# Graph attention kernel: LAG 6, ten ScalarE steps in a turn, and the masks around them in step order

### What does this kernel compute?

```python
h  = jnp.maximum(_layernorm(x, axis=-1), 0.0)          # x: 8192 x 64
Wh = h @ W;  We = entity_embs @ W
scores = (Wh @ a1)[:, None] + (We @ a2)[None, :]       # 8192 x 8192
e = jnp.where(scores > 0, scores, 0.2 * scores)
e = jnp.where(adj > 0, e, -9e15)                       # adj: 8192 x 8192 int32
attention = jax.nn.softmax(e, axis=1)
out = x + elu(attention @ entity_embs + h)
```

### What does the change do?

`LAG` goes from 4 to 6, and `steps_by` takes its maximum over the whole number: steps that a turn leaves over are issued at two to a chunk in the next turn, where before they all came with its first chunk and none with its second. In groups of 8 tiles ten steps go to ScalarE, where it was nine (six groups); in the first group of 4 tiles it is 14, where it was 15. Around a ScalarE step s+3, TensorE writes the masks of s+3 first and those of s+4 second, and both readers wait for their own step's masks. GpSimd's closing operations move to other steps.

```diff
-    LAG = 4
+    LAG = 6
-    ON_ACT = {8: tuple(range(5, 54, 6)), 4: tuple(range(5, 64, 4))}
+    ON_ACT = {8: (7, 13, 19, 23, 29, 35, 39, 45, 51, 55), 4: tuple(range(7, 60, 4))}
...
-            return 0 if g == 0 else NJ * (g - 1) + max(0, (q + 1 - first_chunk[g]) * NJ // (NC * SIZES[g]) - LAG)
+            return 0 if g == 0 else max(0, NJ * (g - 1) + (q + 1 - first_chunk[g]) * NJ // (NC * SIZES[g]) - LAG)
...
-        def masks_by(s):
-
-            return s + 2 if swapped(s) else s if s > 0 and swapped(s - 1) else s + 1
...
-            PLACES = {4: 0, 8: 1, 12: 2, 16: 3, 20: 4, 28: 5, 36: 6, 40: 7, 44: 8, 48: 9, 52: 10}
+            PLACES = {6: 0, 10: 1, 14: 2, 18: 3, 22: 4, 26: 5, 38: 6, 42: 7, 46: 8, 50: 9, 54: 10}
...
-                    act.wait_ge(masked, masks_by(s))
+                    act.wait_ge(masked, s + 1)
...
-                dve.wait_ge(masked, masks_by(s))
+                dve.wait_ge(masked, s + 1)
...
                 if s + 3 < NS and swapped(s + 3):
+                    mask_step(s + 3)
                     mask_step(s + 4)
-                    mask_step(s + 3)
```

### What does the profiler show before the change?

One profiled execution on the slowest core, in us unless ns is written; L12 is line 12 of the kernel. 1 busy time (PEld: TensorE's weight loads), 2 busy tenths in 40 slices (PEclk: granted clock), 3 DMA queues, 4 the chain that ended last, 5 costly groups with the idle time before them and its releaser, 6 DMA issues.

```text
span 1315.6 us, 21620 instructions
## 1 busy us (share of the span) xinstructions
PE 1105.0 (84%) x8683; PEld 455.4 (35%) x8683; DVE 1210.1 (92%) x1162; ACT 1080.5 (82%) x1108; POOL 347.9 (26%) x244
## 2 busy tenths in 40 slices
PE   2517777999899997999899997989899998888897
PEld 1512222433334332433334332433333333333342
DVE  6899998999999999999999999999999998999674
ACT  5858897888888988888888988888888988787575
POOL 0011111112011211222021211222011213889587
PEclk9757888999999999999999999999999999999899
DMA  9589886766566665666576665766566664330000
GB/s 255 224 320 347 306 309 227 254 224 238 206 241 224 242 249 196 239 234 227 215 255 225 234 248 208 248 231 228 206 243 237 223 249 154 129 129 12 5 2 16
DMA packets 55028, 278.24 MB, mean 211 GB/s; under 512 B 21136, under 2 KB 21136, under 8 KB 22160
## 3 DMA queue, kind: packets, MB, share of 16 engines
q1 hardware_dynamic: 53616, 272.66, 58.5%
q0 software_dynamic: 1312, 4.20, 1.0%
HBM read 274.74 MB, written 2.10 MB: 210 GB/s over the span
## 4 chain that ended last, share of the span: by engine, by line
PE 36%; DVE 26%; ACT 19%; issue 16%; POOL 1%; DMA 1%; DVEq 0%; SPq 0%; ACTq 0%; POOLq 0%
PE acc L927 17%; DVE dump L719 14%; DVE weights L765 10%; ACT weights L504 8%; PE masked_ps L908 8%; PE dens L962 7%; ACT codes L490 6%; ACT shifts L548 1%; ACT weights L500 1%; PE aux L980 1%; PE dens L943 1%; PE masked_ps L891 1%; PE aux L875 1%; ACT codes L458 1%; DMA adj_buf<-in_adj 1%
## 5 line engine op out<-in xcount | busy, mean ns | idle before, releaser
L765 DVE SCALAR_TENSOR_TENSOR weights<-u_rows,v_cols,masked_ps 128x1024 f32<-128x1024 f32 (+1 forms) x507 | 569.9, 1156 | 66.0 <-PE masked_ps L908 58.8
L719 DVE CUSTOM_DVE_ANT_0 dump<-s_rows,codes 128x2048 uint8<-128x2048 bf16 x256 | 618.7, 2417 | 8.8 <-ACT codes L490 5.0
L504 ACT ACTIVATE weights<-weights,s_cols 128x1024 f32<-128x1024 f32 (+1 forms) x507 | 519.2, 1048 | 119.2 <-DVE weights L765 114.6
L927 PE MATMUL acc<-weights,ent 128*64 128x512 f32 x2048 | 516.6, 621 | 62.8 <-ACT weights L504 61.5
L490 ACT ACTIVATE codes<-adj_buf 128x2048 fp8e4<-128x2048 int32 x200 | 378.3, 1897 | 10.2 <-DMA adj_buf<-in_adj 10.1
L908 PE MATMUL masked_ps<-shifts,codes 128*128 128x128 bf16 x4096 | 297.3, 222 | 86.8 <-DVE weights L765 26.9
L908 PEld LDWEIGHTS masked_ps<-shifts,codes 128*128 128x128 fp8e4 x4096 | 236.3, 99 | 356.1 <-DVE weights L765 153.7
L962 PE MATMUL dens<-weights,ones 128*32 128x512 f32 x1664 | 224.2, 611 | 0.0
L346 POOL TENSOR_SCALAR codes<-adj_buf 128x2048 uint8<-128x2048 int32 x56 | 107.9, 1927 | 397.0 <-DVE chunk_max L719 208.5
L927 PEld LDWEIGHTS acc<-weights,ent 128*64 128x64 f32 x2048 | 123.4, 138 | 255.2 <-issue 146.7
L361 POOL TENSOR_TENSOR codes<-weights 128x1024 f32<-128x1024 f32 (+1 forms) x64 | 140.9, 2213 | 69.7 <-ACT weights L504 69.4
(11 more groups left out here) (105 smaller groups left out, 345.8 us busy)
## 6 DMA issues: line engine op xcount, KB each, us to landing
adj_buf<-in_adj SPq DMA_DIRECT2D x256, 1024.0 KB, 4.8
ent<-in_L_gnn_entity_embs SPq DMA_DIRECT2D x4, 512.0 KB, 6.8
codes<-in_x SPq DMA_DIRECT2D x4, 512.0 KB, 9.5
x_tile<-in_x POOLq DMA_DIRECT2D x7, 256.0 KB, 5.2
out<-h_tile POOLq DMA_DIRECT2D x7, 256.0 KB, 4.8
x_tile<-in_x POOLq DMA_DIRECT2D x2, 128.0 KB, 5.0
out<-h_tile POOLq DMA_DIRECT2D x2, 128.0 KB, 4.2
a_sb<-in_L_gnn_a SPq DMA_DIRECT2D x2, 0.2 KB, 2.3
```

Of the source, the lines that this page charges most:

```text
L504: nc.scalar.activation(weights[:, n, cols], weights[:, n, cols], ACT.Exp, bias=s2_cols[:, j:j + 1]).then_inc(weights_ready, 1)
L719: dve.tensor_tensor_reduce(out=dump[:, :], in0=s2_rows[:, c * CH:(c + 1) * CH], in1=codes[:, code_slot(g, c), k, :].bitcast(U8), scale=1.0 ...
L765: dve.scalar_tensor_tensor(out=weights[:, n, cols], in0=u_rows[:, g % 2, 0:w], scalar=v_cols[:, j:j + 1], in1=mask_slot(s), op0=ALU.max, o ...
L927: last = pe.matmul(acc[odd * F:(odd + 1) * F, w], ent[:, j + odd, 0:F], weights[:, n, cols.start + w.start:cols.start + w.stop], start=(j ...
```

### How fast was the old version?

| | |
|---|---|
| median of three runs | 1315.18 us (1314.21 to 1318.05) |
| the profiled execution, its span | 1317.39 us, 1315.6 us |
| VectorE busy | 1210.1 us (92%) |
| TensorE busy | 1105.0 us (84%) |
| ScalarE busy | 1080.5 us (82%) |
| GpSimd busy | 347.9 us (26%) |
| mean granted TensorE clock | 0.956 |

### What did the forecast say?

The prediction took VectorE to bound the turns, busy 153.48 of 160 us. From 1315.2 us it subtracted 6.8 (work), 6 (mask waits) and 0.5 (turn starts), giving about 1302 us, between 1291 and 1314 us.

### Faster or slower?

New time over old: 0.9961, so close to no change.

The changed kernel takes 1310.24 us (median of 20 runs, 1303.16 to 1314.91) against 1314.84 us before (20 runs, 1312.49 to 1318.05). The ratio is 0.9961, 95% interval 0.9949 to 0.9973: about 5 us faster, where 13 us were forecast. The times of the changed kernel are spread over 12 us. At both ends they go with the granted TensorE clock: the five shortest runs, 1303.16 to 1305.06 us, have a mean clock of 0.964 to 0.966, the six longest, 1313.85 to 1314.91 us, have 0.952. In between the mean clock alone does not order them (1308.13 and 1311.89 us both have 0.963). The profiled execution is one of the long ones: 1313.85 us, its span 1312.1 us, clock 0.952.

A forecast was written before the change was run, and what follows sets the result against it.

The forecast's parts named there:

- Less waiting for masks, 6 us: Around ScalarE steps: its exp starts about 0.4 us earlier, freeing the bank earlier; 24 us at most, a quarter counted, 6 us.
- Less work for VectorE: VectorE's exponents: six wide ones leave, one half-wide comes back, so VectorE loses some 6.8 us of work.
- The longer lag "only moves" two steps: Behind the last chunk: the longer lag leaves two more wide steps there but only moves them; no cost counted.
- The 0.5 us counted in the sum for the turns' starts: Each turn's start: even spread removes the four-step burst and the chunk without one; 1 us at most, 0.5 in the sum.
- The rival that I named: ScalarE late for TensorE at four-step spacings, losing about 0.2 us at some 60 steps; near 1322 us, slower 0.10.

### Why was the prediction wrong?

The change made the kernel 0.4% faster, 1310.2 against 1314.8 us; 1302 us was forecast. The main cause of the shortfall is the granted TensorE clock, which was in no term of the sum. Beside it two steps failed: VectorE's idle time did not fall, and the work that the tenth ScalarE step takes off VectorE was not won as time.

In what follows the kernel is cut at VectorE's last operation on the row maxima of each group of tiles. Turns 3 to 7 are alike; turn 8, the last with chunks, is half as long in chunks. A stretch is a time in which the clock is at 1.2 instead of 2.4 GHz; most last 3.4 us. Numbers by turn are from one trace of each kernel, and that of the changed kernel is one of its long runs (1313.85 us).

**The clock: not in the sum, and the main cause.** At 1072.57 us the changed kernel was 14.3 us ahead, about what was forecast in all. Turns 3 to 7 had gained only 8.5 us of that. With one stretch in each, a turn went from 149.2 to 146.25 us, which would be 15 us in five turns; but the changed kernel had eight stretches in them, and the kernel before three. Turn 8 then took 144.8 us instead of 136.0, and in it the clock fell twice, for 3.4 and for 13.7 us, where before it fell once for 3.4 us. A kernel with the same instructions in that turn, which differs only in giving one ScalarE step fewer in the groups before, had two stretches of 3.4 us at the same places within 0.5 us and took 140.2 us: the long stretch cost 4.7 us. With the former order of the masks, which that turn does not use, there was only one stretch and the turn took 138.65 us, another 1.5 us less. So I estimate that the clock took about 12 us from the traced run, 6 in turns 3 to 7 and 6 in turn 8, against 8 us by which the median missed the forecast. The timed runs agree: at a mean clock of 0.964 to 0.966 the changed kernel took 1303.2 to 1305.1 us and the kernel before 1313.4 to 1316.5 us, while the changed kernel's six runs at 0.952 took 1314 to 1315 us.

Part of this is luck. In the kernel with one ScalarE step fewer, turns with the same instructions and the same waits of TensorE had no stretch, one, or two. The Trainium skill, "TensorE: Matmul & The Clock Gate", section "HAM oscillation — how this bites in real kernels", says that waits of TensorE inside a steady loop can send its clock back to half. The traces agree so far as that TensorE had waited 2.4 us for VectorE just before the long stretch. It had waited as long before the short ones at that place, so this does not say how long a stretch lasts.

**Less waiting for masks, 6 us: this step failed.** The reasoning was that with ScalarE's masks written first its exp starts sooner and the PSUM bank comes free sooner. VectorE's idle time rose instead, from 105.5 to 117.3 us, and its waits for masks from 58.8 to 73.9 us. In turns 3 to 7 with one stretch each the idle time was the same, 7.7 and 7.6 us, so nearly all that it rose by came with the clock; but the 6 us did not come either. Of the reasoning itself a part holds. With the former order alone put back, a turn with the stretch at the same place was 0.9 us longer (147.15 against 146.25 us), for equal work of VectorE, and turn 2 was 1.5 us longer; I estimate 3 to 6 us over the kernel. But it did not act by the wait that I named: ScalarE's wait before its exp from PSUM, 30.4 us before and 0.0 after, stayed at 1.0 us with the former order, and came back to 26.4 us with the former lag alone and to 17.5 us with the former places alone. And the new places of ScalarE's steps took the gain away: with the nine former places alone put back, VectorE's idle time in a turn with one stretch was 4.5 us, and the kernel took 1303.3 us, 7 us less than with the change.

**Less work for VectorE: its size was right, its worth in time was not.** I counted 6.8 us for exponents that go to ScalarE; they went from 569.9 to 563.5 us. I missed that the new places and the longer lag together also keep the row maxima apart from GpSimd's codes: 618.7 us became 606.6. A row maximum that overlaps a code took 3.01 instead of 2.28 us, and before this happened twice in each of turns 3 to 7. In all VectorE has 15.3 us less to do. But I had taken VectorE as the only bound, at 153.48 us of a window of 160, and passed over TensorE's 145.97. With the former lag alone put back, VectorE had 3.4 us more work in a turn and the turn was only 0.7 us longer (one stretch each). The turns did get 3.0 us shorter in all, but that is the work of the lag and the order: with both, and the nine former places, a turn with one stretch takes 145.3 us against 149.2 before, for only 0.7 us less work on VectorE. The new places take another 2.2 us of work off VectorE and make it 0.9 us longer. The chain of work that ended last lies on TensorE for 54% of the span, where it was 36%. The tenth ScalarE step shows it best. It takes an exponent of 1.2 us off VectorE, and at even spacing the turns with ten were 0.3 us longer than those with nine, without a stretch (143.99 and 143.72 us) and with two (146.91 and 146.65 us); the kernels took 1303.6 and 1303.3 us.

**The longer lag "only moves" two steps: its price was missed at both ends.** With the former lag alone put back the kernel took 1310.5 us, the same, but without a long stretch in turn 8. Turn 8 takes 136.3 us with lag 4 and 138.6 us with lag 6 where no long stretch falls into it, and the end 92.3 against 94.7 us. In exchange the lag and the even spread that goes with it save 8.5 us in turns 1 and 2, where the row maxima take 7.3 us less. The 0.5 us counted in the sum for the turns' starts was far too small.

**The rival that I named**, ScalarE late for TensorE at spacings of four, points at the right place. Without one step of the three pairs at that spacing a turn was 0.5 to 0.6 us shorter at equal clock, though VectorE had 1.0 us more to do, and with the nine former places it was 0.6 to 0.9 us shorter. That is far less than the rival's 0.2 us at each of 60 steps. (The 1322 us given for it does not follow from that price: 12 us on top of the time before would be 1327 us, and less the 6.8 us of saved work 1320 us.)

What stays open: why the changed kernel gets more and longer stretches at half clock than its near neighbours. Two traces of it showed the same stretches at the same times; the five variants showed fewer in turns 3 to 7 (three to five stretches, the changed kernel eight) and none longer than 3.4 us in turn 8. The turns' own instructions do not settle it, as said above; what does was not tried.

### What carries over to other kernels?

When two engines are within a few per cent of each other, work taken off the busier one is paid out only where the other is ahead; look at the waits chunk by chunk, not at the busy shares, before giving away a tenth piece of work. Put a sum at each granted clock into the forecast, and compare turns at equal clock before reading a difference of 1 us: here the clock moved single turns by 1 to 6 us, and the order of the masks was worth 0.9 us of a turn, which the medians did not show. Where GpSimd reads SBUF, keep it beside VectorE instructions that read PSUM, and check that enough of them stand there to cover it.

### What did the runs show of the hardware?

- A granted clock at half for 3.4 us cost 1.0 to 1.7 us of a turn of 147 us, in which VectorE was the busier engine. Where such a stretch lasted 13.7 instead of 3.4 us, it cost 4.7 us more.
- The same instructions with the same TensorE waits of 1.94 and 2.2 us were followed by no stretch at half clock, by one or by two, within one trace.
- Two traces of one kernel had turns equal to 0.1 us and stretches at half clock at the same places, while timed runs of it spread over 12 us, the shortest and the longest with their clock.
- A row maximum of VectorE that overlapped a GpSimd code by 0.86 us took 0.73 us longer; an exponent that reads PSUM beside such a code took its usual 1.28 us.
